# Two-layer graph network on one core: the opening of a staged kernel is reordered, and four node units change stage

### What is the reference?

```python
h = relu(layernorm(x));  x = x + gcn3(gcn2(gcn1(h)))      # each: relu(segment_sum((h@W)[src]*norm) + b), self loops included
h = relu(layernorm(x))
w = edge_weight / max(segment_sum(edge_weight, dst), EPS)[dst]
neigh = segment_max(relu(h @ W_pool + b_pool)[src] * w, dst)
r = h @ W1_self + neigh @ W1_neigh + b1
r = relu(r / max(norm(r), EPS))
neigh2 = segment_sum(r[src] * w, dst) / max(deg, 1)
out = x + relu(r @ W2_self + neigh2 @ W2_neigh + b2)
```

### What was edited?

The bias parts go from SBUF to a DRAM scratch once (3 transfers) and are read back from there into their places in 4 and 12 transfers, where before 12 and 36 went from SBUF to SBUF. The weights and bias columns are issued by ScalarE's queue. The inputs of the edge preparation are issued ahead of the first node loads, VectorE does the segments ahead of all node units, and the other parts of the preparation stand earlier between the units. TensorE waits for the 12 block transfers at the start of "first" and no longer ahead of node unit 3. "table" has 44 node units in place of 48 and "last" 24 in place of 20.

```diff
--- before.py
+++ after.py
@@ -204,33 +204,44 @@
         bias_part = [sb(f"bias_part{k}", [1, NB, P], BF16) for k in range(3)]
         bias3 = sb("bias3", [3, NB, TILES, P], BF16)
         bias36 = sb("bias36", [36, 3, TILES, P], BF16)
-        bias_in, bias_split, bias_out = sem("bias_in"), sem("bias_split"), sem("bias_out")
+        bias_in, bias_split, bias_kept, bias_out, blocks_out = (
+            sem(f"bias_{k}") for k in ("in", "split", "kept", "out", "blocks"))
         bias_two = sb("bias_two", [P, P])
         eps_col = sb("eps_col", [P, 1])
         eps_norm = sb("eps_norm", [P, TILES])
 
-        def const_loads(sp):
+        bias_saved = scratch("bias_saved", [3, NB, P], BF16)
+
+        def bias_loads(sp):
             for k, name in enumerate(BIASES):
                 sp.dma_start(bias_row[:, k, :], B[name].rearrange("(a n) -> a n", a=1)).then_inc(bias_in, 16)
+
+        def const_loads(act):
+            for k in W:
+                act.dma_start(w_sb[k][:, :], W[k]).then_inc(const_in, 16)
             for k, name in enumerate(("gcn1", "gcn2", "one")):
-                sp.dma_start(bias_col[:, k:k + 1], B[name].rearrange("(p a) -> p a", a=1)).then_inc(const_in, 16)
-            sp.dma_start(bias_two[:, :], B["two"].rearrange("(a n) -> a n", a=1).broadcast_to([P, P]))\
-              .then_inc(const_in, 16)
-            for k in W:
-                sp.dma_start(w_sb[k][:, :], W[k]).then_inc(const_in, 16)
-
-        def bias_parts(sp):
+                act.dma_start(bias_col[:, k:k + 1], B[name].rearrange("(p a) -> p a", a=1)).then_inc(const_in, 16)
+            act.dma_start(bias_two[:, :], B["two"].rearrange("(a n) -> a n", a=1).broadcast_to([P, P]))\
+               .then_inc(const_in, 16)
+
+        def bias_save(sp):
             sp.wait_ge(bias_split, 5)
             for k in range(3):
-                for j in range(TILES):
-                    sp.dma_start(bias3[k:k + 1, :, j, :], bias_part[k][:, :, :]).then_inc(bias_out, 16)
+                sp.dma_start(bias_saved[k:k + 1, :, :], bias_part[k][:, :, :]).then_inc(bias_kept, 16)
+
+        def bias_tiles(sp):
+            sp.wait_ge(bias_kept, 16 * 3)
+            for j in range(TILES):
+                sp.dma_start(bias3[:, :, j, :], bias_saved).then_inc(bias_out, 16)
+
+        def bias_blocks(sp):
             sp.wait_ge(consts_set, 6)
             for j in range(TILES):
-                for k in range(9):
-                    sp.dma_start(bias36[9 * j + k:9 * j + k + 1, :, j, :], bias_part[k % 3][:, 0:3, :])\
-                      .then_inc(bias_out, 16)
-
-        CONST_IN, BIAS_OUT = 16 * (4 + len(W)), 16 * (3 * TILES + 9 * TILES)
+                for k in range(3):
+                    sp.dma_start(bias36[9 * j + 3 * k:9 * j + 3 * k + 3, :, j, :], bias_saved[:, 0:3, :])\
+                      .then_inc(blocks_out, 16)
+
+        CONST_IN, BIAS_OUT, BLOCKS_OUT = 16 * (4 + len(W)), 16 * TILES, 16 * 3 * TILES
 
         def const_pool(pool):
             pool.memset(ones3[:, :], 1.0).then_inc(consts_set, 1)
@@ -1505,7 +1516,7 @@
 
 
 
-        UNITS = {"table": 48, "first": 52, 1: 28, 2: 32, 3: 28, 4: 28, "last": 20}
+        UNITS = {"table": 44, "first": 52, 1: 28, 2: 32, 3: 28, 4: 28, "last": 24}
         NODE_UNITS = {"table": UNITS["table"], "first": UNITS["first"], 1: UNITS[1], 2: 0, 3: UNITS[3], 4: UNITS[4], "last": UNITS["last"]}
         NODES, n = {}, 0
         for k in UNITS:
@@ -1527,16 +1538,20 @@
                 for c in n.at(6):
                     node_store(sp, c)
             part = (NODES["table"],)
-            const_loads(sp)
+            bias_loads(sp)
+            prep_loads(sp)
             units(0, 2, part, unit)
-            prep_loads(sp)
+            bias_save(sp)
             prep_zeros(sp)
-            bias_parts(sp)
-            units(2, 4, part, unit)
+            units(2, 3, part, unit)
+            bias_tiles(sp)
             prep_ends(sp)
+            units(3, 4, part, unit)
             prep_carries(sp)
-            units(4, 6, part, unit)
+            units(4, 5, part, unit)
             prep_roots(sp)
+            units(5, 6, part, unit)
+            bias_blocks(sp)
             units(6, 8, part, unit)
             run(sp, UNITS["table"] // RING, part, unit, 2)
 
@@ -1583,19 +1598,17 @@
                     node_rs(dve, c)
             part = (NODES["table"],)
             const_dve(dve)
+            prep_segments(dve)
             dve.wait_ge(const_in, CONST_IN)
             dve.wait_ge(consts_set, 7)
             units(0, 3, part, unit)
-            prep_segments(dve)
+            prep_between(dve)
             units(3, 4, part, unit)
-            prep_between(dve)
+            prep_degrees(dve)
+            prep_factors(dve)
             units(4, 5, part, unit)
-            prep_degrees(dve)
-            units(5, 6, part, unit)
-            prep_factors(dve)
-            units(6, 7, part, unit)
             prep_tables(dve)
-            units(7, 8, part, unit)
+            units(5, 8, part, unit)
             run(dve, UNITS["table"] // RING, part, unit, 2)
 
         def table_act(act):
@@ -1622,11 +1635,12 @@
                 for c in n.at(1):
                     node_sd(act, c)
             part = (NODES["table"],)
+            const_loads(act)
             act.wait_ge(const_in, CONST_IN)
             act.wait_ge(consts_set, 7)
-            units(0, 5, part, unit)
+            units(0, 4, part, unit)
             prep_act(act)
-            units(5, 8, part, unit)
+            units(4, 8, part, unit)
             run(act, UNITS["table"] // RING, part, unit, 2)
 
         def table_pe(pe):
@@ -1653,9 +1667,9 @@
             pe.wait_ge(consts_set, 7)
             units(0, 3, part, unit)
             pe.wait_ge(bias_out, BIAS_OUT)
-            units(3, 7, part, unit)
+            units(3, 4, part, unit)
             prep_pe(pe)
-            units(7, 8, part, unit)
+            units(4, 8, part, unit)
             run(pe, UNITS["table"] // RING, part, unit, 2)
 
         passed("table", "first", EG, [], {"scattered": FOUR})
@@ -1812,6 +1826,7 @@
         def first_pe(pe):
             begin("first")
             pe.wait_ge(p_tables, 1)
+            pe.wait_ge(blocks_out, BLOCKS_OUT)
             def unit(e, n):
                 for c in n.at(6):
                     node_ss(pe, c)
```

### What did one profiled run look like?

The page is one execution under the profiler, slowest core; times in us unless marked ns, Lnnn a source line. Parts: engine busy times, 40 slices in busy tenths (PEclk is TensorE's granted clock), DMA queues, the critical chain, the costliest instruction groups (busy, mean ns, idle before and its releaser), DMA issues.

```text
span 2755.5 us, 63221 instructions
## 1 busy us (share of the span) xinstructions
PE 2444.2 (89%) x14763; PEld 1776.0 (64%) x14763; DVE 2171.7 (79%) x9010; ACT 2001.3 (73%) x5479; POOL 1788.5 (65%) x1785
## 2 busy tenths in 40 slices
PE   1899999999999999999999877779999999998870
PEld 0566666766666666676777555557777777776550
DVE  2888889998989888897999767658888778885660
ACT  0699998888888888887667567667877766665760
POOL 0377777776666666625777577737666266666777
PEclk9899999999999999999999889889999999998885
DMA  1222236655555555545888699976767578777431
GB/s 42 58 78 77 77 103 162 172 160 160 161 155 160 159 159 161 155 139 166 225 229 229 189 303 306 306 223 205 224 219 217 180 221 240 241 238 221 158 122 63
DMA packets 588238, 486.45 MB, mean 177 GB/s; under 512 B 71388, under 2 KB 485330, under 8 KB 588037
## 3 DMA queue, kind: packets, MB, share of 16 engines
q1 hardware_dynamic: 531588, 395.54, 48.3%
q0 software_dynamic: 56448, 88.86, 12.5%
HBM read 252.93 MB, written 232.77 MB: 176 GB/s over the span
## 4 chain that ended last, share of the span: by engine, by line
PE 58%; POOL 11%; issue 10%; DVE 8%; SPq 5%; ACT 4%; DMA 3%; DVEq 0%; ACTq 0%; POOLq 0%
PE bank L263 12%; POOL node_table L847 7%; PE bank L412 5%; PE bank L526 4%; PE bank L398 4%; PE bank L481 4%; PE bank L893 4%; PE bank L1412 4%; PE bank L279 4%; PE bank L388 4%; PE bank L499 3%; PE bank L1413 3%; DMA root_ring<-root_rows 2%; PE bank L956 2%; POOL out L847 2%
## 5 line engine op out<-in xcount | busy, mean ns | idle before, releaser
L841 POOL DMA_INDIRECT ring<-table,edge_i x784 | 793.9, 1013 | 492.3 <-issue 274.1
L263 PE MATMUL bank<-ident,buf 128*128 128x128 f32 x3136 | 452.9, 284 | 69.9 <-DVE n_nm L506 38.7
L841 POOL DMA_INDIRECT ring<-x,edge_i x392 | 399.4, 1019 | 177.2 <-issue 109.7
L263 PEld LDWEIGHTS bank<-ident,buf 128*128 128x128 f32 x3136 | 376.1, 146 | 179.8 <-issue 162.5
L370 ACT ACTIVATE buf<-ring,n_shift,n_rs 128x128 f32<-128x128 f32 x784 | 321.4, 486 | 7.2 <-DVE n_shift L362 7.2
L463 ACT ACTIVATE buf<-ring,n_shift,n_rs 128x128 f32<-128x128 f32 x784 | 322.1, 492 | 0.9 <-DVE n_shift L455 0.9
L847 POOL DMA_INDIRECT node_table<-edge_t,edge_i x196 | 196.1, 1001 | 160.2 <-DVE edge_t L775 100.8
L884 DVE TENSOR_TENSOR_SCAN buf<-seg_ring,buf,bank 128x512 f32<-128x512 bf16 x192 | 244.1, 1271 | 50.4 <-PE bank L263 39.7
L398 PE MATMUL bank<-buf,w_gcn 128*128 128x512 f32 x392 | 214.9, 632 | 42.8 <-DMA bias<-bias_part 41.0
L499 PEld LDWEIGHTS bank<-ones_col,buf 128*128 128x128 f32 x1568 | 202.8, 195 | 71.7 <-issue 64.0
L841 POOL DMA_INDIRECT e_pg<-node_table,edge_i x196 | 198.1, 1011 | 59.7 <-issue 59.7
(11 more groups left out here) (181 smaller groups left out, 5539.7 us busy)
## 6 DMA issues: line engine op xcount, KB each, us to landing
table<-ring SPq DMA_DIRECT2D x392, 256.0 KB, 3.1
ring<-x SPq DMA_DIRECT2D x196, 256.0 KB
out<-ring SPq DMA_DIRECT2D x196, 256.0 KB
seg_ring<-segment_rows SPq DMA_DIRECT2D x245, 128.0 KB
ring<-table SPq DMA_DIRECT2D x98, 256.0 KB
x_dst<-ring SPq DMA_DIRECT2D x49, 256.0 KB, 2.8
ring<-table,edge_i POOLq DMA_INDIRECT x784
ring<-x_dst SPq DMA_DIRECT2D x49, 256.0 KB, 5.6
```

The costliest lines, as they stand in the source:

```text
L263: last = pe.transpose(to[:, j * P:(j + 1) * P], rows[:, j, :], ident[:, :])
L841: pool.indirect_dma_start(out=to[:, c.s, j, :], out_offset=None, in_=from_, in_offset=index_of(k, c, j), bounds_check=limit.register, oob_ ...
```

### What were the times without the change?

| | before |
|---|---|
| median of three runs | 2762.1 us (2760.03 to 2768.71) |
| the profiled execution | 2757.4 us, its span 2755.5 us |
| TensorE busy | 2444.2 us, 89% of the span |
| VectorE busy | 2171.7 us, 79% |
| ScalarE busy | 2001.3 us, 73% |
| GpSimd busy | 1788.5 us, 65% |
| the chain that ended last | PE 58%, GpSimd 11%, issue 10%, VectorE 8% of the span |

### What was predicted before the run?

It took SyncE's queue, issuing bias copies for 33.8 us, to bound the start. 40 to 45 us gained at "first", less 27.4 us in "last", gave 13 to 18 us net: 2747 us, range 2732 to 2761.

### Did it help?

Run time went down by 0.55%.

The kernel took 2745.2 us (median of five runs, 2741.6 to 2753.3) beside 2760.4 us before in the same comparison: a ratio of 0.9945, 95% interval 0.992 to 0.997, so 15.1 us or 0.55% faster. The profiled execution took 2746.7 us, its span 2744.9 us, which is 10.6 us under the span before.

The account below looks back on a forecast made before the run.

Parts of the forecast that it names:

- The opening: Start of the kernel: carries at about 27 us, 35 us earlier; scatters at 65, gathers at 321 us, about 40 us earlier.
- The gathers bound the start of "first": Start of "first": TensorE about 50 us earlier, but its edge work waits for gathers only 40 us earlier; 40 to 45 gained.
- The units cost their full time at the end: Four node units at 6.85 us each: "table" gets 27.4 us shorter and "last" 27.4 us longer.
- the two halves: 40 to 45 us gained at the start of "first", less 27.4 us in "last": 13 to 18 us net.
- handed on whole by the stages between: TensorE-bound stages after the start of "first" hand on the 40 to 45 us gained there.
- The slow read-back through DRAM: Read-back and slow edge-input issues hold the queue, tables only 20 us earlier: about 2770 us; chance of slower 0.08.

### Why was the prediction right?

The forecast was 13 to 18 us net and 2747 us. Measured were 15.1 us and 2745.2 us.

**The main cause.** The gain is that the bias copies hold SyncE's queue for less time. Before, 48 transfers filled the queue for 33.75 us, from 27.09 to 60.89 us. The carries of the edge preparation, written by 31 us, stood behind them until 61.86 us, and TensorE itself waited 41.0 us for the copies, which is why no matmul ran from 30 to 60 us. With the route through DRAM as the only change TensorE's wait was 16.9 us, the carries went out at 37.06 us, and the kernel took 2737.0 us beside 2762.8 us. The whole opening, with the node units left where they were, took 2729.0 us. The change as made took 2745.2 us, since its other half, the four units moved to the last stage, gave back 14 to 19 us of that gain (13.9 us between the profiled spans, 16.2 us between the medians, 18.6 us when each is taken from its own runs of the kernel before).

**The opening: held.** The prediction had the carries at 27 us, the scatters at 65 us and the gathers at 321 us. They came at 27.75, 64.23 and 320.04 us. The Trainium skill, "Perfetto Trace Analysis", section "What 'DMA-bound' means", counts a sequencer's track that is solid with DMA slices as a bound of its own, of descriptor generation and not of data movement. The trace agrees that the movement of data was no bound: the 48 slices stood back to back on SyncE's track, while from 30 to 60 us the DMA engines were busy for 1% of the time. This is the row of that stretch before (stretch, length, busy us and instructions of TensorE, its weight loads, VectorE, ScalarE and GpSimd, granted clock, DMA share, GB/s):

```profile
30.00:60.00 30.00, 0.00 (x0) 0.00 (x0) 2.35 (x13) 0.00 (x0) 0.00 (x0) 1.00 0.01 2
```

**The gathers bound the start of "first": held.** The prediction said that TensorE would arrive about 50 us earlier and the gathers only 40 us, so that 40 to 45 us would be won. The gathered factors were first used 53.7 us earlier and last used 40.1 us earlier. With four units more taken out of the first stage, that last use did not move (1170.5 beside 1169.5 us), and the wait for gathered rows grew from 11.2 to 38.7 us. But it is the move that makes the gathers the bound: with the opening changed and the units left in place, the gathers of the factors began as early (330.0 beside 330.8 us), and no wait for them was left.

**The units cost their full time at the end: held.** Four units at 6.85 us are 27.4 us, and the last stage's stretch from its first waited node load to its last load of results grew by 26.4 us (119.8 to 146.2 us). Moving the units with nothing else changed made the kernel 23.6 us slower: the gathers of the factors start no earlier there (374.3 us, before 372.6 us), so the shorter first stage won next to nothing.

**What the prediction left unsaid.** It summed the two halves to a gain and did not say that one half was a loss. Its own numbers imply it: of the 50 us, 27.4 are the move, so the opening alone would have won 22.6 us, more than the 13 to 18 us of both, and the move would cost 5 to 10 us. Measured, the opening alone won 33.7 us by the medians (24.5 us by the profiled spans), and the move cost 14 to 19 us: taking four units out of the first stage brought the last use of the gathered factors forward by only 8.6 us, while the last stage grew by 26 us. The prediction valued the opening too low and the move too high, and the two errors partly cancel. That the sum came out so close is in part luck. The prediction also left out TensorE's own wait for the copies; it had to shorten along with the carries' delay, since with TensorE alone arriving earlier (the units moved and nothing else) the last use came only 1.1 us earlier.

**What was off.** The gain was taken to be handed on whole by the stages between; in the profiled executions 40.1 us at the end of "first" were 36.9 us at the last stage's node load, and less 26.4 us only 10.5 us were left, under the forecast 13 to 18 us. The slow read-back through DRAM that the prediction feared did not come: 3 stores, 4 and 12 reads took 0.86, 3.09 and 3.82 us of the queue.

**What stays open.** Medians and profiled executions differ: the medians fell by 15.1 us and the spans by 10.6 us; with the move undone, 33.7 us and 24.5 us. The profiled execution of before (2757.4 us) was itself one of its faster ones. The stretches above are read from single executions and hold to some microseconds. It was not tried whether fewer copies without the scratch, or the 48 copies issued behind the carries, would win as much; in the second case TensorE's wait for them would still stand.

### What carries over to other kernels?

When work is moved from one stage to another, ask of both ends what would otherwise be waited for: here the first stage ran beside 196 scatters on GpSimd that had to end before the next stage's gathers could start, so most of the work was free to stay there (four units cost 8.6 us in that place), while at the end every unit stood ahead of a load that 52 scatters waited for (the same four cost 26 us). Many small constant copies on one queue cost their issue time in series (33.75 us for 48 here), and whatever stands behind them in that queue, or waits for them on another engine, pays for it, here with the DMA engines 1% busy. Split a change of two halves before judging it: here a 34 us gain and a loss of about 16 us together looked like a modest win.

### What did the runs show of the hardware?

The issue time of a SyncE transfer did not go by its bytes. The 36 copies of one partition with three runs of 128 elements, SBUF to SBUF, took 638 ns each (median); the 12 reads of three partitions with three runs each, DRAM to SBUF, three times the bytes, took 278 ns; the 4 reads of three partitions with six runs took 696 ns, like the 675 ns of the 12 copies of one partition with six runs. From the view of the tile `bias`, before and then after (ns min/median/max; start of the first and of the last):

```profile
L230 SPq DMA_DIRECT2D bias<-bias_part x36: 635/638/691, 35.9 to 60.2; - x36
L226 SPq DMA_DIRECT2D bias<-bias_part x12: 674/675/852, 27.1 to 35.2; - x12
```

```profile
L241 SPq DMA_DIRECT2D bias<-bias_saved x12: 265/278/312, 66.0 to 69.6; - x12
L235 SPq DMA_DIRECT2D bias<-bias_saved x4: 688/696/882, 24.6 to 27.0; - x4
```

The 33.75 us fell to 7.77 us by fewer transfers and by cheaper ones. Whether the source (SBUF or DRAM), the number of partitions or the number of runs sets the time was not tried apart.

The wait at the start of "first" also showed in TensorE's granted clock. From 330 to 380 us it was 0.86 of 2.4 GHz on the mean in the kernel after, so part of the stretch ran at the lower level of 1.2 GHz, with TensorE busy for 37.6 of the 50 us; with the move undone it was 1.00, the whole stretch at 2.4 GHz, with 44.6 us busy:

```profile
330.00:380.00 50.00, 37.61 (x181) 24.86 (x180) 33.84 (x171) 32.92 (x80) 38.73 (x38) 0.86 0.41 106
```

```profile
330.00:380.00 50.00, 44.62 (x243) 28.97 (x241) 44.73 (x232) 44.87 (x111) 38.73 (x38) 1.00 0.41 118
```

These are the rows of that stretch, the kernel after and then the kernel with the move undone, read as the row above. GpSimd's share is the same in both, 38.73 us for 38 gathers: in the kernel after the other engines wait for these, while with the move undone they still have node units to compute.
